# Graph aggregation in 100 tiles of 125 nodes with 18 gathers instead of 98 tiles of 128 nodes with 19

### Which function is being tuned?

```python
edge_index = jnp.stack([src, dst])
# graph part: HW = H @ W; row, col = edge_index
# AHW = segment_sum(edge_weight[:, None] * HW[col], row, 12500)
x = x + _L0_gnn_ref(_layernorm(x), edge_index, edge_weight, W, b)          # AHW + b
# expert part, on xn = layernorm(x) * gamma + beta:
# logits = xn @ Wr + br; top 2 of 8, softmax over the two
# y = sum over e of w_e * (gelu(xn @ W1[e] + b1[e]) @ W2[e] + b2[e])
x = x + _L0_ffn_ref(_layernorm(x)[None], gamma, beta, Wr, br, W1, b1, W2, b2)[0]
```

### Which lines change?

Tiles have R = 125 nodes, so that 100 of them make up the 12,500 exactly and the special case of a last short tile goes. Each takes 18 gathers of 128 rows. The tile of a node is found by a multiplication by 8389 and a shift by 20, its row in the tile by subtracting 125 times the tile. The tiles of the second stage use 125 partitions, and the one-hot matrices 125 columns. The pairs are dealt into parts of 6, 8, 8, 8, 8, 7 and 5; the groups become 149, where there were 147, and the ring of tokens holds 12 pairs. The diff is cut to its core; in the same way every `P` and `[:, ...]` of the second stage becomes `R` and `[0:R, ...]`.

```diff
-    TILES = ceil_div(N, P)
+    R = 125
+    TILES = N // R
     PAIRS = TILES // 2
-    LAST = N - (TILES - 1) * P
...
+    TILE_SCALE, TILE_SHIFT = 8389, 20
...
-    CPT = 19
+    CPT = 18
     CAP = CPT * P
     FREE = CAP - SL
...
-    PART_PAIRS = [6, 8, 8, 8, 7, 7, 5]
+    PART_PAIRS = [6, 8, 8, 8, 8, 7, 5]
...
-    RING, YR, OR = 11, 9, 12
+    RING, YR, OR = 12, 9, 12
...
-            ((2 * CPT, D), f32), ((2 * CPT, P), f32), ((4, D), f32), ((2 * KD, P), f32),
+            ((2 * CPT, D), f32), ((2 * CPT, R), f32), ((4, D), f32), ((2 * KD, R), f32),
...
-                    sp.dma_start(xpair[:, 2 * h:2 * h + 2, :], x_tiles[:, 2 * p:2 * p + 2, :]).then_inc(s_x_ld[h], 16)
+                sp.dma_start(xpair[0:R, 2 * h:2 * h + 2, :], x_tiles[:, 2 * p:2 * p + 2, :]).then_inc(s_x_ld[h], 16)
...
-            step(v.tensor_single_scalar(word0[:, 0:n], src_raw, 9, ALU.arith_shift_right))
+            scaled = part0
+
+            step(v.tensor_scalar(scaled, src_raw, float(TILE_SCALE), None, ALU.mult))
+            step(v.tensor_single_scalar(word0[:, 0:n], scaled, TILE_SHIFT + 2, ALU.arith_shift_right))
...
-            step(v.tensor_scalar(spare[:, 0:n], src_raw, 7, DIGITS - 1, ALU.arith_shift_right, ALU.bitwise_and))
+            step(v.tensor_scalar(spare[:, 0:n], scaled, TILE_SHIFT, DIGITS - 1, ALU.arith_shift_right, ALU.bitwise_and))
...
-            step(v.tensor_single_scalar(spare[:, 0:n], src_raw, 7, ALU.arith_shift_right))
+            step(v.tensor_single_scalar(spare[:, 0:n], scaled, TILE_SHIFT, ALU.arith_shift_right))
...
-            def encode(done, src_, dst_, w_, out0, out1, t0, t1):
-
-                v.tensor_scalar(t0, src_, P - 1, 16, ALU.bitwise_and, ALU.logical_shift_left)
+            def encode(done, row_, dst_, w_, out0, out1, t1):
+
                 v.tensor_scalar(t1, w_, 3, 0x1F800000, ALU.logical_shift_right, ALU.bitwise_and)
                 done(v.tensor_scalar(out0, w_, 3, 0x1FFF0000, ALU.logical_shift_left, ALU.bitwise_and))
-                v.scalar_tensor_tensor(out1, dst_, NODES | 0x20000000, t0, ALU.bitwise_or, ALU.bitwise_or)
+                v.scalar_tensor_tensor(out1, row_, 16, dst_, ALU.logical_shift_left, ALU.bitwise_or)
                 done(v.scalar_tensor_tensor(out0, w_, 0x1FFF, out0, ALU.bitwise_and, ALU.bitwise_or))
-                v.tensor_tensor(out1, out1, t1, ALU.bitwise_or)
+                v.scalar_tensor_tensor(out1, t1, NODES | 0x20000000, out1, ALU.bitwise_or, ALU.bitwise_or)
...
-            encode(step, src_raw, dst_raw, w_raw.bitcast(i32), word0[:, 0:n], word1[:, 0:n], part0, part1)
+            step(v.scalar_tensor_tensor(part0, spare[:, 0:n], -float(R), src_raw, ALU.mult, ALU.add))
+            encode(step, part0, dst_raw, w_raw.bitcast(i32), word0[:, 0:n], word1[:, 0:n], part1)
...
-                    last = v.tensor_scalar(onehot_w[:, s * CPT + c, :], iota_row[:, :], row_f[:, u:u + 1], edge_wf[:, u:u + 1],
+                    last = v.tensor_scalar(onehot_w[:, s * CPT + c, :], iota_row[:, 0:R], row_f[:, u:u + 1], edge_wf[:, u:u + 1],
                                            ALU.is_equal, ALU.mult)
...
-                    last = mm(ps[:, AGG + s, 0:D], onehot_w[:, s * CPT + c, :], gathered[:, s * CPT + c, :],
+                    last = mm(ps[0:R, AGG + s, 0:D], onehot_w[:, s * CPT + c, :], gathered[:, s * CPT + c, :],
                               start=(c == 0), stop=(c == CPT - 1))
```

More of the change, by code:

```diff
@@ L83, in gnn_moe @@
     EPS = 1e-5
-    TILES = ceil_div(N, P)
+    R = 125
+    TILES = N // R
     PAIRS = TILES // 2
-    LAST = N - (TILES - 1) * P
+    assert TILES * R == N and TILES % 2 == 0 and TILES <= P
     R0, T0 = 125, 4
@@ L99, in gnn_moe @@
     assert ROUNDS % 2 == 0 and 0 < TAIL < P
+    TILE_SCALE, TILE_SHIFT = 8389, 20
+    assert all(n * TILE_SCALE >> TILE_SHIFT == n // R for n in (0, R - 1, R, N - R, N - 1)) and R * TILE_SCALE - (1 << TILE_SHIFT) >= 16
+    assert 2 * N * (R * TILE_SCALE - (1 << TILE_SHIFT)) < 2 * R * TILE_SCALE
     NOBUCKET, NODES, EARLY = 127, 1 << 14, 2 * RC
-    assert N <= NODES - 2 * P
+    assert N <= NODES - 2 * P and NOBUCKET * R + R <= NODES
     DIGITS = 4
@@ L121, in groups_of @@
     def groups_of(a, b):
-        real = 2 * (min(b * 2 * P, N) - a * 2 * P)
-        return (real + NE * (GT - 1)) // GT
+        return (2 * (b - a) * 2 * R + NE * (GT - 1)) // GT
     NG = [groups_of(*part) for part in PARTS]
@@ L141, in gnn_moe @@
     TAIL_GROUPS = list(range(g, GROUPS))
-    RING, YR, OR = 11, 9, 12
+    RING, YR, OR = 12, 9, 12
     assert max(PART_PAIRS) + LATER + 1 <= RING
-    FREE_ROW = 2 * PART_PAIRS[-1]
-    assert PARTS[-1][0] % RING == 0 and FREE_ROW + 4 * 3 <= 2 * RING
+    FREE_ROW = 4
+    assert not {p % RING for p in range(*PARTS[-1])} & set(range(FREE_ROW // 2, FREE_ROW // 2 + 6))
     def part_of(p):
@@ L165, in gnn_moe @@
         edge_lists = nc.dram_tensor("edge_lists", [TILES * CAP, 2], f32, kind="Internal").ap()
-        residual = nc.dram_tensor("residual", [TILES * P, D], f32, kind="Internal").ap()
+        residual = nc.dram_tensor("residual", [N, D], f32, kind="Internal").ap()
         expert_in = nc.dram_tensor("expert_in", [SLOTS, D], f32, kind="Internal").ap()
@@ L175, in gnn_moe @@
         eps = sb("eps", [P, 1])
-        real_row = sb("real_row", [P, 1])
         group_ids = sb("group_ids", [1, GROUPS], i32)
-        logits = sb("logits", [P, TILES, NE])
-        slot = sb("slot", [P, TILES, 2], i32)
-        gate = sb("gate", [P, 2, TILES])
+        logits = sb("logits", [R, TILES, NE])
+        slot = sb("slot", [R, TILES, 2], i32)
+        gate = sb("gate", [R, 2, TILES])
         small0 = sb("small0", [P, 64])
-        small = sb("small", [P, 64])
+        small = sb("small", [R, 64])
         ARENA = 43840
@@ L232, in gnn_moe @@
         out_ring = gathered[:, 0:2 * OR, :]
-        onehot_rows = onehot_w.rearrange("p c r -> p (c r)").rearrange("p (r d) -> p r d", d=D)
+        onehot_rows = onehot_w.rearrange("p c r -> p (c r)")[:, 0:4 * 4 * D].rearrange("p (r d) -> p r d", d=D)
         y_ring = ([tok_ring[:, FREE_ROW + 4 * r:FREE_ROW + 4 * r + 4, :] for r in range(3)] + [gathered[:, 2 * OR + 4 * r:2 * OR + 4 * r + 4, :] for r in range(2)]
@@ L240, in gnn_moe @@
         (eq, score, oh12, rdata, rreset, rcum, rlog) = carve(
-            sb("route", [P, MAXT * NE * 3 + KM * NE + 3 * NE * (KM + 1)]),
+            sb("route", [R, MAXT * NE * 3 + KM * NE + 3 * NE * (KM + 1)]),
             [((MAXT, NE), f32), ((MAXT, NE), f32), ((KM, NE), f32), ((NE, KM + 1), f32), ((NE * (KM + 1),), bf16),
              ((NE, KM + 1), f32), ((MAXT, NE), f32)])
[L244 to L247, removed]
+        m1, m2, pick = sb("m1", [R, MAXT]), sb("m2", [R, MAXT]), sb("pick", [R, MAXT])
+        falling = sb("falling", [R, NE])
+        rsmall = sb("rsmall", [R, 3, NE])
+        rcount = sb("rcount", [R, NE], i32)
         AGG, TOKT, LOGIT, XT, HB, YB = 0, 2, 3, 4, 5, 7
@@ L297, in gnn_moe @@
         list_rows = edge_lists.rearrange("r w -> (r w)").rearrange("(r w) -> r w", w=D)
-        x_tiles = x[0:(TILES - 1) * P, :].rearrange("(t p) d -> p t d", p=P)
-        out_tiles = out[0:(TILES - 1) * P, :].rearrange("(t p) d -> p t d", p=P)
-        res_tiles = residual.rearrange("(t p) d -> p t d", p=P)
+        x_tiles = x.rearrange("(t p) d -> p t d", p=R)
+        out_tiles = out.rearrange("(t p) d -> p t d", p=R)
+        res_tiles = residual.rearrange("(t p) d -> p t d", p=R)
         in_rows = expert_in.rearrange("(g p) d -> p g d", p=P)
@@ L441, in store_residual @@
                 sp.wait_ge(s_tok, p + 1)
-                sp.dma_start(res_tiles[:, 2 * p:2 * p + 2, :], xpair[:, 2 * h:2 * h + 2, :]).then_inc(s_res_st[h], 16)
+                sp.dma_start(res_tiles[:, 2 * p:2 * p + 2, :], xpair[0:R, 2 * h:2 * h + 2, :]).then_inc(s_res_st[h], 16)
             def load_final(j):
@@ L449, in load_final @@
                     sp.wait_ge(s_out_st[r], 16 * (j // OR))
-                sp.dma_start(out_ring[:, 2 * r:2 * r + 2, :], res_tiles[:, 2 * j:2 * j + 2, :]).then_inc(s_fetch_ld[r], 16)
+                sp.dma_start(out_ring[0:R, 2 * r:2 * r + 2, :], res_tiles[:, 2 * j:2 * j + 2, :]).then_inc(s_fetch_ld[r], 16)
             def store_final(j):
@@ L455, in store_final @@
                 sp.wait_ge(s_out, j + 1)
[L456 to L460, removed]
+                sp.dma_start(out_tiles[:, 2 * j:2 * j + 2, :], out_ring[0:R, 2 * r:2 * r + 2, :]).then_inc(s_out_st[r], 16)
             load_records(0)
@@ L506, in _ @@
                 uses = ceil_div(PAIRS - r, OR)
-                sp.wait_ge(s_out_st[r], 16 * uses + (16 if LAST_PAIR % OR == r else 0))
+                sp.wait_ge(s_out_st[r], 16 * uses)
         @block.gpsimd
@@ L523, in _ @@
                             base=0, pattern=[[-1, P]], channel_multiplier=1)
-            q.affine_select(out=real_row[:, :], in_=ones[:, 0:1], compare_op=ALU.is_gt, fill=0.0,
-                            base=LAST, pattern=[[0, 1]], channel_multiplier=-1)
```

(72 more changed lines are left out.)

### What did one profiled run look like?

How to read it: one execution, slowest core, us unless ns; L and a number is a source line. 1 busy time by engine, 2 the same in 40 slices (tenths; PEclk the granted TensorE clock), 3 DMA queues, 4 the chain that set the end, 5 groups by cost and what they waited for, 6 DMA issues and landing times.

```text
span 3436.7 us, 43551 instructions
## 1 busy us (share of the span) xinstructions
PE 2540.7 (74%) x13562; PEld 2187.5 (64%) x13562; DVE 1713.5 (50%) x4625; ACT 781.2 (23%) x1728; POOL 2336.9 (68%) x2396
## 2 busy tenths in 40 slices
PE   5888862545458776689866898679886888598894
PEld 5777762434357665578655777568775777487773
DVE  9999993343334343344443444434452444333444
ACT  3444420000012121122211222122221222123231
POOL 2333336777777777777777777777777777776477
PEclk8999986767689888899978999889998998899997
DMA  4555504444345443455534555445554555456687
GB/s 139 177 173 176 173 19 121 139 142 143 109 138 163 139 147 124 143 163 156 163 128 138 162 161 160 133 143 170 163 153 137 164 148 157 132 170 190 184 278 240
DMA packets 355716, 529.14 MB, mean 154 GB/s; under 512 B 65547, under 2 KB 279201, under 8 KB 355537
## 3 DMA queue, kind: packets, MB, share of 16 engines
q0 software_dynamic: 112288, 299.43, 29.0%
q1 hardware_dynamic: 190515, 176.17, 16.7%
q10 hardware_dynamic: 52734, 51.35, 4.5%
HBM read 379.43 MB, written 147.30 MB: 153 GB/s over the span
## 4 chain that ended last, share of the span: by engine, by line
POOL 56%; issue 25%; DVE 9%; PE 8%; DMA 1%; ACT 0%; ACTq 0%; SPq 0%; DVEq 0%; POOLq 0%
POOL U L586 49%; POOL expert_in L598 6%; PE ps L1455 3%; PE ps L1442 3%; DVE U L790 2%; DVE U L782 1%; PE ps L1392 1%; POOL U L627 1%; DVE small L733 1%; DMA U<-expert_in 1%; DVE U L700 1%; DVE U L1049 0%; DVE U L752 0%; DVE U L788 0%; DVE U L757 0%
## 5 line engine op out<-in xcount | busy, mean ns | idle before, releaser
L586 POOL DMA_INDIRECT U<-features,U x1862 | 1789.5, 961 | 573.1 <-issue 566.4
L1392 PE MATMUL ps<-U 128*128 128x256 f32 x3724 | 957.7, 423 | 630.2 <-DMA U<-features,U 630.0
L1392 PEld LDWEIGHTS ps<-U 128*128 128x128 f32 x3724 | 796.6, 216 | 779.6 <-DMA U<-features,U 649.2
L1455 PE MATMUL ps<-U 128*128 x2352 | 541.9, 384 | 21.6 <-ACT U L1230 16.8
L1442 PE MATMUL ps<-U 128*128 128x256 f32 x2352 | 534.4, 380 | 17.6 <-DVE U L947 15.7
L894 DVE TENSOR_SCALAR U<-iota_row,U 128x128 f32<-128x128 f32 x1862 | 487.9, 360 | 25.2 <-PE ps L1392 24.1
L1442 PEld LDWEIGHTS ps<-U 128*128 128x128 f32 x2352 | 447.2, 190 | 82.4 <-DVE U L947 21.8
L1455 PEld LDWEIGHTS ps<-U 128*128 128x128 f32 x2352 | 438.2, 191 | 90.6 <-issue 36.4
L1230 ACT ACTIVATE U<-ps,U 128x256 f32<-128x256 f32 x588 | 241.3, 471 | 947.6 <-PE ps L1442 947.0
L947 DVE COPY U<-ps 128x512 f32<-128x512 f32 x147 | 101.5, 690 | 620.8 <-PE ps L1282 616.6
L539 POOL DMA_INDIRECT edge_lists<-U,list_at x128 | 164.9, 1289 | 357.4 <-issue 215.4
(11 more groups left out here) (150 smaller groups left out, 1915.7 us busy)
## 6 DMA issues: line engine op xcount, KB each, us to landing
expert_in<-zeros SPq DMA_DIRECT2D x74, 512.0 KB, 6.0
U<-expert_in SPq DMA_DIRECT2D x147, 256.0 KB, 4.0
expert_out<-U ACTq DMA_DIRECT2D x147, 256.0 KB, 3.1
U<-features,U POOLq DMA_INDIRECT x1862
U<-in_b SPq DMA_DIRECT2D x147, 128.0 KB, 3.7
residual<-U SPq DMA_DIRECT2D x49, 256.0 KB, 3.8
U<-residual SPq DMA_DIRECT2D x49, 256.0 KB, 5.3
U<-in_x SPq DMA_DIRECT2D x25, 500.0 KB
```

Source lines behind the costliest of these rows:

```text
L586: q.indirect_dma_start(out=gathered[:, s * CPT + c, :], out_offset=None, in_=features[:, :], in_offset=bass.IndirectOffsetOnAxis(ap=src_ro ...
L1392: last = mm(ps[:, AGG + s, 0:D], onehot_w[:, s * CPT + c, :], gathered[:, s * CPT + c, :], start=(c == 0), stop=(c == CPT - 1))
L1455: last = mm(ps[:, YB, j * D:(j + 1) * D], hT[:, k, j * P:(j + 1) * P], W2_all[:, bass.ds(e * (KH * D) + k * D, D)], start=(k == 0), stop=( ...
```

### How fast was the old version?

| what | value |
|---|---|
| median of 3 runs | 3444.44 us (3442.36 to 3447.04) |
| the profiled execution's own time | 3438.56 us |
| its span | 3436.7 us |
| GpSimd (POOL) busy | 2336.9 us, 68% |
| TensorE (PE) busy, mean granted clock | 2540.7 us, 74%, 0.87 |
| VectorE (DVE) busy | 1713.5 us, 50% |
| chain that ended last | POOL 56%, issue 25%, DVE 9%, PE 8% |
| issue to landing, median: scatter to / fetch from the experts | 2.4 / 4.0 us |
| 0 to 430 us: busy DVE / PE / POOL | 417.2 / 343.9 / 132.5 us |
| 520 to 2900 us: busy DVE / PE / POOL | 989.6 / 1719.5 / 1800.9 us |
| 3200 to 3437 us: busy DVE / PE / POOL | 106.6 / 170.4 / 163.3 us |

### Faster or slower?

New time over old: 1.0294, so slower.

The kernel takes 3546.53 us, median of 4 runs (3541.96 to 3550.9), against 3445.74 us: 1.0294 times as long, with an interval of 1.0276 to 1.0312. It became slower by 101 us, though 62 gathers are gone. The profiled execution has a span of 3540.0 us.

What follows compares the result with a forecast made beforehand. The prediction took GpSimd's serial issue of gathers to bound the long middle; 71 + 3 - 5 - 5 = 64 us less gave 3380 us, range 3358 to 3405.

Steps and rivals of the forecast that it cites:

- The tail keeps its 26 groups and the last part its 5 pairs.: After the last gather: the count of expert groups and pairs stays as before, so no time was added there.
- the four added ones: Added pair of tiles: four more fetches, expected to hide behind TensorE at no cost.
- that of the scatters: Between the gathers: the added pair brings four more scatters, 4 x 1.28 = 5 us.
- the limit: Long middle, about 520 to 3000 us: GpSimd issues gathers one after the other, 1.265 us each.
- the saving: Whole kernel: 71 us from 56 gathers, 3 from the last three pairs, less 5 and 5, makes 64 us less.
- The added passes of the sorting stage: VectorE-bound sorting stage: 100 one-hot columns instead of 98 and a pass or two more over the indices, perhaps 5 us.
- the risks that the prediction named: List overflow, or TensorE, slower with 125 columns or at a lower clock, holding up the gathers; slower overall had chance 0.09.
- a list overflow: One of 100 lists exceeds 2264 records against a mean of 2125, about three standard deviations; strongest way to slower.
- the slow path: On overflow: a serial gather and scatter for each of 1661 columns, some 6 us each, kernel about 14,000 us.

### Why was the prediction wrong?

**The cause of the slower time** is that transfers of 125 rows are moved far more slowly than those of 128. The new kernel changed three things at once, the gathers, the tiles and the shape of every transfer of a tile, and the last one accounts for the loss. With that shape repaired (direct transfers issued as 112 and 13 partitions, scatters and fetches filled up to 128 rows) and all else of the change kept, the kernel took 3385.27 us in place of 3546.53. The old kernel, made to move only 125 rows of each tile, took 3610.91 us against 3439.91 for the kernel before beside it, while with 120 rows it took 3451.91.

**The step that failed** is the one that let the tail after the last gather stand as it was: "The tail keeps its 26 groups and the last part its 5 pairs." The count of the work was right and its price was not. The tail went from 325 to 455 us. Its SyncE queue sends the residual's loads, the result's stores and the experts' inputs one after the other; a residual load over 125 partitions held that queue 2.26 us in the median against 0.42, and inputs queued behind landed 11 to 13 us after their issue, so that TensorE waited 102.8 us for them where it had waited 9.0. With the direct transfers alone issued as 112 and 13 partitions the tail was 379 us. The rest is mostly the fetches: the prediction expected the four added ones to hide behind TensorE, but all 200 went from 0.97 to 1.23 us, and only with scatters and fetches back at 128 rows as well was the tail 333 us.

**A second mis-sized term** is that of the scatters. The prediction counted four added ones, 5 us, at the price of 128 rows. But all 180 that stand between the gathers changed price, from 0.98 to 1.21 us, which is 180 x 0.235 = 42 us. With scatters and fetches alone put back over 128 rows the gathers ended 33 us earlier. That is most of why they ended only 27 us before those of the old kernel and not some 60.

**Right were** the limit and, nearly, the saving. The long middle is bound by GpSimd's issue of gathers, 962 ns and a gap of 0.30 us each, as before; with both kinds of transfers repaired the last gather starts at 3049.7 us in place of 3111.7, 62 us earlier where the sum had 64. That kernel's 3385.27 us is within 6 us of the forecast of 3380 us; it is 57 us less than the 3442.27 us of the kernel before beside it and not 64, mainly since its tail is 8 us longer. The added passes of the sorting stage, put at 5 us, moved the first gather by 1.1 us.

Of the risks that the prediction named, TensorE did not slow with 125 columns, 422 ns for a matmul against 423, and the gathers waited 1.8 us for it in all. Its granted clock fell in the tail, from 0.89 to 0.78 on average, where it waited for inputs, and fell as far in the old kernel that moves 125 rows. Nor did a list overflow: there is no trace of the slow path, which was put at some 10,000 us more.

**How 125 is split** over the 16 DMA engines is not in the profile, which shows no single one. The Trainium skill, "DMA: Bandwidth & Descriptors", section "Why a DMA increments its semaphore by 16 and not by 1", states that a transfer is spread over the largest number of engines, at most 16, that divides the outermost dimension (leaving out those of size 1) of both its sides. By that rule, which is an estimate here and no measurement, 128 and 112 go over 16 engines, 120 over 15, 13 over 13, and 125 over 5. The measurements agree in that 125 stands apart, for residual loads (0.42 us for 128, 0.40 for 120, 2.3 to 2.5 for 125) and for fetches (0.95, 0.99 and 1.21 us).

The time of the packets points the same way. While the first residual loads of the tail held SyncE's queue, that queue (packets, MB, share of 16 engines) moved, in the kernel before from 3152 to 3161 us and in the new one from 3130 to 3156 us:

```profile
q1 hardware_dynamic: 1606, 1.55, 67.5%
```
```profile
q1 hardware_dynamic: 2340, 2.34, 26.5%
```

A share of 26.5% is the time of 4.2 engines, 67.5% that of 10.8. So the loads over 125 partitions used little of the engines' time although their queue always had more to move; five engines would be 31%. Which engines carried the packets, no run here shows. Nor was the old kernel run with only its direct or only its indirect transfers cut to 125 rows.

### What carries over to other kernels?

A tile's row count is also the shape of every transfer of that tile. Before changing it, price the scatters, loads and stores at the new count, as their own terms, and not only the operation that the change is for: 120 and 128 were nearly alike here, 125 was not. A repair of one slow transfer can look small because another hides it, so repair them together before judging one.

### What did the runs show that was not expected?

- An indirect DMA over 128 rows is issued faster than one over 125, 0.95 against 1.21 us for a fetch, with more bytes.
- Splitting a direct transfer of 125 partitions into 112 and 13 made it cheaper: 0.44 us of issue for each part in the median, against 2.26 us for the whole.
- Slow transfers of one shape delay those of another. In the tail TensorE waited 102.8 us for inputs of 256 KB over 128 partitions in the new kernel, 110.0 in the old one that moves 125 rows, 26.1 in the new one with the direct transfers split, and 9.0 in the kernel before. The median landing over a whole run hides this: 5.0, 4.1, 3.9 and 4.0 us.
